# Graph attention on one core: alpha's input, the values and the radial layers moved to other places in the loop's step

### Which function is being tuned?

```python
h = jnp.maximum(_layernorm(x), 0.0)
msg_src = h @ w_src + b_src
msg_dst = h @ w_dst
message = msg_src[edge_src] + msg_dst[edge_dst]
rad_w = silu(silu(edge_scalars @ fc_w1 + fc_b1) @ fc_w2 + fc_b2) @ fc_w3 + fc_b3
message = message * edge_attr * rad_w
message = message @ w_sep + b_sep                 # alpha's input and the values
alpha = smooth_leaky_relu(msg_h[:, :, :AH]); value = msg_h[:, :, AH:]
score = jnp.einsum('ehk,ahk->eh', alpha, alpha_dot)
att = segment_softmax(score, edge_dst, n_nodes)
out = segment_sum(value * att, edge_dst, n_nodes) @ w_proj + b_proj
return x + out
```

### What was edited?

TensorE: a step now does the transposition of tile t, the second layer of t+1, the aggregation, the scores, alpha's input of t-1, the third layer of t+1, the first layer of t+2, the values of t-1 and the destination rows of t+1. ScalarE and VectorE are put in an order to match: the smoothing and the 0.25 part of alpha are those of tile t-1, and VectorE scales the radial weights ahead of them and of the softmax's step. The waits inside `radial`, `z1`, `z2` and `dst_part` are as before.

```diff
 DVE  step
                     if there(t) and there(t + 2):
                         prepare_hotT(*later(g, j, 2))
+                    if there(t) and there(t + 1):
+                        scale_rad(*later(g, j, 1))
+                    if there(t - 1):
+                        add_quarter(*later(g, j, -1))
                     if group(g - 1):
                         soft(g - 1, j)
-                    if there(t):
-                        dve.wait_ge(s_a, t + 1)
-                        dve.wait_ge(s_sil, t + 1)
-                        dve.scalar_tensor_tensor(sil[:, j % 8], a_ps[:, :], 0.25, sil[:, j % 8], ALU.mult, ALU.add).then_inc(s_al, 1)
-                        if there(t + 1):
-                            scale_rad(*later(g, j, 1))
 ACT  step
                     if there(t) and there(t + 1):
-                        first(*later(g, j, 1))
+                        second(*later(g, j, 1))
+                    if there(t - 1):
+                        smooth(*later(g, j, -1))
+                    if there(t) and there(t + 2):
+                        first(*later(g, j, 2))
                     if there(t - 1):
                         copy_values(*later(g, j, -1))
-                    if there(t):
-                        act.wait_ge(s_a, t + 1)
-                        need(act, s_sc, 4 * g + j // 4 - 1)
-                        act.activation(sil[:, j % 8], a_ps[:, :], ACT.Silu, bias=ba[:, :]).then_inc(s_sil, 1)
-                        if there(t + 1):
-                            second(*later(g, j, 1))
 PE  step
                         last.then_inc(s_xT, 1)
                         if there(t + 1):
-                            z1(*later(g, j, 1))
+                            z2(*later(g, j, 1))
                     if there(t - LAG):
                         ...
                         aggregate(*later(g, j, -LAG))
-                    if j % 4 == 0 and there(t - 1):
-                        scores(g if j else g - 1, j // 4 - 1 if j else 3)
+                    if j % 4 == 1 and there(t - 2):
+                        scores(g if j > 1 else g - 1, j // 4 - 1 if j > 1 else 3)
                     if group(g - 1):
                         soft(g - 1, j)
-                    if there(t):
-                        pe.wait_ge(s_msg, t + 1)
-                        need(pe, s_al, t)
-                        pe.matmul(a_ps[:, :], lhsT=wa[:, :], rhs=msgT[:, q], start=True, stop=True).then_inc(s_a, 1)
-                        if there(t + 1):
-                            z2(*later(g, j, 1))
-                        need(pe, s_vout, t)
-                        for s in range(SUB):
-                            last = pe.matmul(v_ps[:, s * P:(s + 1) * P], lhsT=msgT[:, q, s * P:(s + 1) * P], rhs=wv[:, :], start=True, stop=True)
-                        last.then_inc(s_v, 1)
-                        if there(t + 1):
-                            radial(*later(g, j, 1))
-                            dst_part(*later(g, j, 1))
+                    if there(t - 1):
+                        alpha_in(*later(g, j, -1))
+                    if there(t) and there(t + 1):
+                        radial(*later(g, j, 1))
+                        if there(t + 2):
+                            z1(*later(g, j, 2))
+                    if there(t - 1):
+                        values(*later(g, j, -1))
+                    if there(t) and there(t + 1):
+                        dst_part(*later(g, j, 1))
```

More of the change, by code:

```diff
@@ L1145, in accumulate, with add_quarter @@
                                              ALU.mult, ALU.add).then_inc(s_run, 1)
+                def add_quarter(g, j):
+                    t = G * g + j
+                    dve.wait_ge(s_a, t + 1)
+                    dve.wait_ge(s_sil, t + 1)
+                    dve.scalar_tensor_tensor(sil[:, j % 8], a_ps[:, :], 0.25, sil[:, j % 8], ALU.mult, ALU.add).then_inc(s_al, 1)
                 def step(g, j):
@@ L1202, in copy_weights, with smooth @@
                     act.activation(wval[:, j % 2, :, :, AH], wT[:, :, at:at + H], ACT.Copy).then_inc(s_pc, 1)
+                def smooth(g, j):
+                    t = G * g + j
+                    act.wait_ge(s_a, t + 1)
+                    need(act, s_sc, 4 * g + j // 4 - 1)
+                    act.activation(sil[:, j % 8], a_ps[:, :], ACT.Silu, bias=ba[:, :]).then_inc(s_sil, 1)
                 def step(g, j):
@@ L1231, in _ @@
                 second(0, 0)
+                first(0, 1)
                 stream(act, step)
@@ L1314, in soft, with alpha_in, values @@
                         pe.matmul(misc_ps[:, 0:H], lhsT=drop_hot[:, :], rhs=drop_w[:, :], start=True, stop=True).then_inc(s_fp, 1)
+                def alpha_in(g, j):
+                    t = G * g + j
+                    pe.wait_ge(s_msg, t + 1)
+                    need(pe, s_al, t)
+                    pe.matmul(a_ps[:, :], lhsT=wa[:, :], rhs=msgT[:, j % 2], start=True, stop=True).then_inc(s_a, 1)
+                def values(g, j):
+                    t = G * g + j
+                    need(pe, s_vout, t)
+                    for s in range(SUB):
+                        last = pe.matmul(v_ps[:, s * P:(s + 1) * P], lhsT=msgT[:, j % 2, s * P:(s + 1) * P], rhs=wv[:, :], start=True, stop=True)
+                    last.then_inc(s_v, 1)
                 def step(g, j):
                     t = G * g + j
-                    q = j % 2
                     if there(t):
@@ L1350, in _ @@
                 radial(0, 0)
+                z1(0, 1)
                 dst_part(0, 0)
```

### Where does the old version spend its time?

How to read it: one execution, slowest core, us unless ns; L and a number is a source line. 1 busy time by engine, 2 the same in 40 slices (tenths; PEclk the granted TensorE clock), 3 DMA queues, 4 the chain that set the end, 5 groups by cost and what they waited for, 6 DMA issues and landing times. The chain is left out here.

```text
span 5664.5 us, 139580 instructions
## 1 busy us (share of the span) xinstructions
PE 5195.7 (92%) x34597; PEld 3930.4 (69%) x34597; DVE 4328.6 (76%) x9063; ACT 2084.6 (37%) x4631; POOL 3749.3 (66%) x3882
## 2 busy tenths in 40 slices
PE   4505999999999999999999999999999999999977
PEld 1204777777777777777777777777777777777753
DVE  6733788787788878887878878778788878788867
ACT  1102443434343434343434343434343434344411
POOL 4535777776677767776767767767677767777714
PEclk7557999999999999999999999999999999999955
DMA  4225666666666666666667666766666667676724
GB/s 140 70 67 130 181 183 187 182 188 177 183 184 186 184 177 187 183 186 179 188 180 189 182 181 180 188 177 188 175 188 181 187 174 189 179 190 182 187 63 113
DMA packets 1089217, 964.92 MB, mean 170 GB/s; under 512 B 201290, under 2 KB 923975, under 8 KB 1088081
## 3 DMA queue, kind: packets, MB, share of 16 engines
q1 hardware_dynamic: 937327, 709.76, 45.4%
q0 software_dynamic: 108784, 223.44, 15.9%
q10 hardware_dynamic: 42290, 22.48, 1.3%
HBM read 809.08 MB, written 149.15 MB: 169 GB/s over the span
## 5 line engine op out<-in xcount | busy, mean ns | idle before, releaser
L1036 POOL DMA_INDIRECT gath<-msg_src,idx x3328 | 3483.6, 1047 | 1458.9 <-issue 973.3
L1183 ACT ACTIVATE h<-z_ps,b 128x256 f32<-128x256 f32 x832 | 394.9, 475 | 1860.0 <-PE z_ps L1241 1837.7
L1282 PE MATMUL rad_ps<-wval,hot 128*128 128x136 f32 x6656 | 950.1, 287 | 56.6 <-DVE rads L1110 32.4
L1222 ACT ACTIVATE sil<-a_ps,ba 128x512 f32<-128x512 f32 x832 | 572.4, 688 | 1053.5 <-PE a_ps L1338 1051.7
L1282 PEld LDWEIGHTS rad_ps<-wval,hot 128*128 128x128 f32 x6656 | 854.9, 195 | 77.5 <-issue 72.7
L1343 PEld LDWEIGHTS v_ps<-wv,msgT 128*128 128x128 f32 x6656 | 875.3, 192 | 43.8 <-issue 0.5
L1338 PE MATMUL a_ps<-msgT,wa 128*128 128x512 f32 x1664 | 891.6, 618 | 9.0 <-DVE msgT L1154 8.7
L1343 PE MATMUL v_ps<-wv,msgT 128*128 128x128 f32 x6656 | 878.5, 275 | 0.0
L1110 DVE SCALAR_TENSOR_TENSOR rads<-rad_ps,b,ea_bc 128x512 f32<-128x512 f32 x832 | 623.5, 749 | 277.7 <-PE rad_ps L1256 269.4
L1154 DVE TENSOR_TENSOR msgT<-xT_ps,rads 128x512 f32<-128x512 f32 x832 | 575.6, 692 | 309.7 <-PE xT_ps L1322 291.2
L1166 DVE SCALAR_TENSOR_TENSOR sil<-a_ps,sil 128x512 f32<-128x512 f32 x832 | 571.0, 686 | 226.1 <-ACT sil L1222 181.6
(11 more groups left out here) (218 smaller groups left out, 4797.9 us busy)
## 6 DMA issues: line engine op xcount, KB each, us to landing
ea_bc<-ea_rows SPq DMA_DIRECT2D x832, 256.0 KB
win<-msg_dst SPq DMA_DIRECT2D x1664, 96.0 KB
sums<-run SPq DMA_DIRECT2D x832, 136.0 KB
rel_bc<-rel_rows SPq DMA_DIRECT2D x832, 128.0 KB
attr<-in_edge_attr_t SPq DMA_DIRECT2D x1664, 32.0 KB
gath<-msg_src,idx POOLq DMA_INDIRECT x3328
msg_dst<-dst_parts ACTq DMA_DIRECT2D x98, 96.0 KB, 1.6
pen_g<-pen_rows SPq DMA_DIRECT2D x208, 32.1 KB
```

Of the source, the lines that this page charges most:

```text
L1036: pool.indirect_dma_start(gath[:, u, s], None, msg_src, bass.IndirectOffsetOnAxis(ap=idx[:, j // 8, at:at + 1], axis=0)).then_inc(s_gath[u ...
L1222: act.activation(sil[:, j % 8], a_ps[:, :], ACT.Silu, bias=ba[:, :]).then_inc(s_sil, 1)
L1282: last = pe.matmul(rad_ps[:, i, CE:CE + AW], lhsT=hot[:, j % 2, s], rhs=wval[:, j % 2, s].rearrange("p h k -> p (h k)"), start=(r == 0), s ...
```

### How long did it take before?

| | us |
|---|---|
| median of 3 runs | 5669.65 (5661.94 to 5675.45) |
| profiled execution, own time | 5666.38 |
| its span | 5664.5 |
| TensorE busy | 5195.7 (92%) |
| VectorE busy | 4328.6 (76%) |
| GpSimd busy | 3749.3 (66%) |
| ScalarE busy | 2084.6 (37%) |

### Faster or slower?

The kernel now needs 6.4% more time.

The changed kernel takes 6029.13 us (median, 6026.63 to 6033.18) against 5666.95 us for the kernel before in the same comparison: a ratio of 1.0639, 95% interval 1.0628 to 1.0651, or 362 us more. The profiled execution's span is 6026.9 us.

The account below looks back on a forecast made before the run. The prediction took TensorE to bound the loop before the change. A wait of 12/16 x 0.7 = 0.53 us a step, less some 0.13, gave 0.40 x 832 = 333 us more, so about 6005 us, range 5920 to 6080.

Parts of the forecast that it names:

- TensorE bounds the loop before: Loop before the change: TensorE's instructions follow almost without gap, a step without scores lasts 5.39 us, VectorE idles between operations.
- the write ends 3.29 us after the transposition: VectorE's write of tile t-28's run, which radial(t+1) needs: starts 2.94 us after the transposition, ends at 3.29.
- A wait of about 0.7 us and a step of 6.1: TensorE reaches radial after 2.67 us, waits 0.62 us plus a hand-over; a step comes to about 6.1 us.
- scores fill the wait: In steps with scores, one in four, their 1.06 us on TensorE fills the wait before radial.
- the small waits: Slack for alpha's input, the values and the second layer's activation recovers small waits, roughly 0.1 us a step.
- the softmax's steps only fill the hole: In some steps the softmax's own matmuls fill radial's wait; with recovered waits, this takes off some 0.13 us a step.
- 0.40 us a step: Net loss over the loop: 0.53 us less some 0.13; times 832, this gives 333 us.
- The term for the main wait: Radial's wait for the accumulation on TensorE: 12/16 x 0.7 = 0.53 us a step.
- the 0.13 us taken off: Deduction per step for recovered waits and for steps in which the softmax's own matmuls fill the hole.
- The way to "not slower": VectorE runs its chain early enough that radial never waits: about 5620 us; chances 0.04 faster, 0.03 within 0.2%.

### Why was the prediction right, and which term was not?

The main cause of the 362 us is one wait that the change did not touch but moved. The third radial layer of tile t+1 may start only when VectorE has written the run of tile t-28, in the same step. Before, it came last but one in TensorE's step, 4.09 us after the transposition, and the write was done at 3.29. The change put it in the middle: TensorE gets there after 2.66 us and starts it at 3.35. A step without scores went from 5.39 to 6.07 us. With the third layer and the first behind it put back behind the values, and all else of the change left, the kernel took 5774.72 us instead of 6029.13: 254 of the 362 us; with the third layer alone put back there, it took 5723.31: 306 of them.

- That TensorE bounds the loop before, with almost no gaps: right. From 1000 to 5000 us of the kernel before, the idle time that the trace puts down to waits adds up to 48 us.
- That the write ends 3.29 us after the transposition and keeps that place: right to the hundredth, because VectorE's chain (message, one-hot, weighing, two accumulations) starts with the transposition itself. With the accumulation put behind the next one-hot in VectorE's list, 0.3 us later, the kernel took 6193.27 us, and with it put ahead of the weighing 5968.72, so the step hangs on that write.
- A wait of about 0.7 us and a step of 6.1: measured 0.69 from arrival to start, and 6.07 to 6.08. The third layer, the first, the values and the destination rows behind it took 2.72 us, as summed.
- That scores fill the wait: right. Steps with scores took 6.67 us against 6.64.
- That the small waits give back roughly 0.1 us a step: about a third of that, and not for the reason given. Alpha's input, the values and the second layer's activation got more slack, but TensorE hadn't waited for them. The 0.99 us between the starts of the values and of the third layer could be read as such a wait; with the third layer put back behind the values the activation is done early, and 0.98 us remain. With this slack kept and the rest of the change taken back the kernel took 5664.99 us, 1.0011 times the kernel before. What was given back is another wait: TensorE's aggregation waited for VectorE's scaling in two steps of 16, which took 7.14 and 5.47 us instead of 6.64 and 5.39, and the change puts that scaling earlier. That is 0.04 us a step.
- That the softmax's steps only fill the hole: half right. Its small matmuls did fill it (6.22 and 6.07 us in two such steps, the medians from 1000 to 5000 us; without the wait they take 6.13 and 5.90), and that is worth more than the 0.03 us a step that the forecast left for it. But two steps of 16 wait longer, for which it had nothing: the one with the transposed weights took 7.14 us instead of 5.82, because the exponentials came later on ScalarE, and the one in which VectorE rescales the running sum first took 6.52 where the other waiting steps take 6.08.

The forecast of 6005 us came out 24 us low: its 0.40 us a step are 0.435 measured (362/832). That it is so close is in part luck. The term for the main wait was right, eight plain steps of 16 with 0.69 us each; in the 0.13 us taken off, waits that were given back and steps that were filled are about as large as forecast together but otherwise divided, and the two longer waits come on top.

The way to "not slower" would have needed the write to be done 0.7 us earlier. Its chain starts with an operation that needs the transposition of the same step. And with the accumulation put ahead of the weighing, it waited for TensorE's aggregation of the same step and was still written only 3.11 us after the transposition, when TensorE arrives after 2.66. An aggregation ahead of the transposition was not tried.

The whole slowdown can be taken back in three moves. Ratios to the kernel before: 1.0639 with the change; 1.0202 with the third layer and the first behind the values; 1.0117 with the first layer not directly behind the third; 1.0011 with VectorE doing the softmax's step ahead of the scaling again. These are what each move gave back in this order, and not shares of the change as it was made. The first move takes the wait for the accumulation out of the plain steps. The second undoes what the first had brought: in the changed kernel the first layer and the values take 0.55 + 0.89 = 1.44 us together, against 0.44 + 0.99 = 1.43 before, so that the place of the first layer costs next to nothing there. The third works together with the first: VectorE's scans stand behind a scaling that waits for the third layer, the next message starts late (1.54 us after the transposition in one such step instead of 0.6), and the accumulation with it. In the changed kernel itself the scans just fit, since the third layer comes early there; the step from 1.0117 to 1.0011 was measured with it late, and how much of it the change as made pays was not measured apart.

That the wait is there at all comes from the layout: the third layer writes columns 0 to 255 of the two banks from whose columns 256 to 391 VectorE accumulates. The Trainium skill ("PSUM — Partial Sum Buffer", PSUM bank collisions raise a hardware error) says that PSUM, which holds these banks, is to be guarded by semaphores by bank and quarter of the partitions (by bank in the simple version), not by address, since disjoint columns of one bank collide as well. No run here took the guard away.

### What carries over to other kernels?

Before moving an instruction in an engine's list, go through every wait in it and ask at which moment of the step the producer is done; a wait that is free at the end of a step may have to be paid in its middle, even if the instruction itself and its wait stay word for word the same. Slack given to a dependence that nobody waits for gives nothing: look first whether the gap shrinks when the producer is early. And when a scaling or copy is put ahead of other work in an in-order list, ask what that work will now wait for.

### What did the runs show of the hardware?

Where float32 matmuls with matrices of 128 rows stand next to the pair with 64 rows, TensorE took about 0.1 us longer on either side. The values take 0.89 us to the next start when the destination rows follow (5.63 - 4.74 in the step of after, 3005.63 being the start of the destination rows) and 0.98 when the third layer, with its 64-row weights, follows. The first layer takes 0.44 to 0.45 us behind the transposition or alpha's input and 0.55 behind the third layer; 51 us came back when only that neighbourhood was changed. The Trainium skill ("TensorEngine Tiling (Array Packing)", Key Properties) says that a change of the tiling mode drains TensorE; these rows fit that. They don't show it to be the cause: ahead of the pair, the cheaper case differs in type too (the destination rows are bf16).

With the accumulation put ahead of the weighing, VectorE started it 0.32 us after the modelled end of the aggregation that released it, whereas TensorE started the third layer 0.06 us after the end of the accumulation that released it. An estimate that had the write done at 2.95 us, where 3.11 was measured, came out 119 us too low (5850 against 5968.72); about 29 us of that are waits behind the last tile, which it had left out.
